# Moving the last mixes, measurements and turned probabilities of a fused two-layer graph kernel within their engines' queues

## What was changed

On GpSimd the row bias of pair 0 is dropped (VectorE makes it now), the power that ends the last two tiles' deviations comes ahead of a group of row sums, and the last low half of the values comes one place later. On ScalarE the last tanh and the high half of turned pair 4 come ahead of the first exponents, and the high half of keys 3 and that of turned probabilities 0 ahead of the second exponents. On VectorE the last two mixes come ahead of the low half of turned pair 3; adding the mix to x is parted from the measuring (`add_only`, `new_moments`), and the list of pair 3 is written out in a new order, with the shifts of the last two tiles behind the low half of turned probabilities 1.

```diff
@@ gpsimd
             values_low(1)
             inv_new_deviation(CT * LAST, CT * LAST + 2)
-            row_bias(0)
             outer_part(0)
             row_bias(1)
             outer_part(1)
@@
                 values_low(p - 1)
-                row_sums(p - 3)
                 if p == 4:
                     inv_new_deviation(CT * LAST + 2, NT)
+                row_sums(p - 3)
@@
             outer_part(NQ - 2)
-            values_low(NQ - 1)
             row_sums(NQ - 2)
             outer_part(NQ - 1)
+            values_low(NQ - 1)
             row_sums(NQ - 1)
@@ scalar
             h1T_high(3)
             values_high(2)
+            tanh_mix(LAST, 2, CT)
+            h1T_high(4)
             exponents(0, 0)
             exponents(0, 1)
-            tanh_mix(LAST, 2, CT)
-            for p in range(3, NQ - 1):
-                if p > 3:
-                    values_high(p - 1)
+            keys_high(3)
+            pT_high(0)
+            exponents(1, 0)
+            exponents(1, 1)
+            for p in range(4, NQ - 1):
+                values_high(p - 1)
                 h1T_high(p + 1)
                 exponents(p - 2, 0)
                 keys_high(p)
@@ vector
-            def add_mix(p, r0, r1):
+            def add_only(p, r0, r1):
...
                                          in1=words, op0=ALU.mult, op1=ALU.add).then_inc(x1_ready, n)
+
+            def new_moments(p, r0, r1):
+                n, last = r1 - r0, CT * p + r1
                 eng.wait_ge(x1_ready, last)
...
+            def add_mix(p, r0, r1):
+                add_only(p, r0, r1)
+                new_moments(p, r0, r1)
@@
                                   AX, ALU.max, negate=True).then_inc(mw_ready, 1)
-                if p < ROWS_ON_POOL:
+                if 1 <= p < ROWS_ON_POOL:
                     return
                 eng.wait_ge(mw_ready, p + 1)
                 eng.wait_ge(lift_ready, p + 1)
-                eng.wait_ge(row_b_ready, p)
+                wait(eng, row_b_ready, p)
                 eng.scalar_tensor_tensor(out=row_b[:, own], in0=neg_mw[:, own], scalar=s_post[:, 0:1],
                                          in1=lift[:, own], op0=ALU.mult, op1=ALU.min).then_inc(row_b_ready, 1)
@@
             keys_low(2)
             keep_values(2)
+            mix(LAST, 2)
+            mix(LAST, 3)
             h1T_low(3)
             maxima(0)
             maxima(1)
-            mix(LAST, 2)
-            mix(LAST, 3)
-            for p in range(3, NQ - 1):
-                if p >= 4:
+            h1T_low(4)
+            add_only(LAST, 2, CT)
+            keys_low(3)
+            pT_low(0)
+            keep_values(3)
+            maxima(2)
+            new_moments(LAST, 2, CT)
+            shifts(NT - 4, NT - 2)
+            for p in range(4, NQ - 1):
+                if p > 4:
                     maxima(p - 2)
-                    results(p - 4)
+                results(p - 4)
                 h1T_low(p + 1)
                 keys_low(p)
-                if p in (3, 4):
-                    shifts(2 * p + 6, 2 * p + 8)
                 pT_low(p - 3)
                 keep_values(p)
-                if p == 3:
-                    add_mix(LAST, 2, CT)
+                if p == 4:
+                    shifts(NT - 2, NT)
```

## The computation

```python
h = jnp.maximum(_layernorm(x, axis=-1), 0.0)
x = x + _L0_gnn_ref(h, ...)
h = jnp.maximum(_layernorm(x, axis=-1), 0.0)
x = x + _L1_gnn_ref(h, ...)
# layer 0
h = x @ W_sa
scores = s_left[:, None] + s_right[None, :]
e = jnp.where(adj_a != 0, jnp.exp(-jax.nn.leaky_relu(scores, 0.01)), 0.0)
attn = e / (jnp.sum(e, axis=1, keepdims=True) + 1e-05)
x_a = attn @ h
x_b = adj_b @ (x @ W_gcnb) + b_gcnb
return jax.nn.sigmoid(attn_a * x_a + attn_b * x_b)
# layer 1
query = x @ Wq.T + bq
key = x @ Wk.T + bk
value = x @ Wv.T + bv
a = jnp.where(mask, query @ key.T * scale, 0.0)
scores = (a + b + edge_encoding) * jnp.where(mask, 1.0, -1000000.0)
softmax = jax.nn.softmax(scores, axis=-1) * mask
return softmax @ value
```

## Baseline

| what | value |
|---|---|
| median of 3 runs (lowest, highest) | 245.1 us (243.83, 246.31) |
| the profiled execution's own time | 245.12 us |
| its span in the trace | 243.3 us |
| mean granted TensorE clock | 0.988 |
| TensorE matmul busy | 222.8 us (92%) |
| VectorE busy | 186.1 us (76%) |
| ScalarE busy | 158.6 us (65%) |
| GpSimd busy | 60.1 us (25%) |

### One profiled run, no edit

One profiled execution on the slowest core, in us unless ns is written; L12 is line 12 of the kernel. 1 busy time (PEld: TensorE's weight loads), 2 busy tenths in 40 slices (PEclk: granted clock), 3 DMA queues, 4 the chain that ended last, 5 costly groups with the idle time before them and its releaser, 6 DMA issues.

```text
span 243.3 us, 5347 instructions
## 1 busy us (share of the span) xinstructions
PE 222.8 (92%) x2032; PEld 193.2 (79%) x2032; DVE 186.1 (76%) x453; ACT 158.6 (65%) x303; POOL 60.1 (25%) x113
## 2 busy tenths in 40 slices
PE   0788998999999999999999999999999999769972
PEld 0657887888978878888888888888888889659960
DVE  2689596699956696679986389987699677678694
ACT  3567834899376649495753594767995655759750
POOL 2552810000006000001640001630022224356550
PEclk9999999999979999999999999999999999999998
DMA  6999299008897100175230000000000000011214
GB/s 189 323 390 369 74 317 370 7 3 253 266 347 290 58 0 3 49 298 172 39 136 0 4 0 4 0 3 0 0 3 1 3 0 4 0 44 46 74 37 157
DMA packets 20091, 26.34 MB, mean 108 GB/s; under 512 B 1888, under 2 KB 11872, under 8 KB 20064
## 3 DMA queue, kind: packets, MB, share of 16 engines
q1 hardware_dynamic: 19520, 25.72, 30.8%
q10 hardware_dynamic: 544, 0.27, 0.4%
HBM read 23.88 MB, written 2.10 MB: 107 GB/s over the span
## 4 chain that ended last, share of the span: by engine, by line
PE 77%; DVE 9%; ACT 6%; issue 3%; POOL 2%; DMA 2%; DVEq 0%; ACTq 0%; POOLq 0%
PE bank_b L1019 23%; PE bank_a L1043 11%; PE bank_a L1045 11%; PE bank_a L1047 11%; PE bank_a L967 7%; PE bank_l L967 3%; PE bank_b L967 2%; DMA e_slot<-in_gate_w 2%; PE bank_l L959 2%; PE bank_a L1181 1%; ACT adjt L644 1%; DVE adjt L1765 1%; PE bank_l L1069 1%; POOL st L583 1%; DVE adjt L1777 1%
## 5 line engine op out<-in xcount | busy, mean ns | idle before, releaser
L1045 PE MATMUL bank_a<-hd,e_hi 128*128 128x257 f16 x256 | 70.6, 276 | 0.0
L1043 PE MATMUL bank_a<-hd,e_hi 128*128 128x257 f16 x256 | 70.1, 274 | 0.0
L1047 PE MATMUL bank_a<-hd,e_lo 128*128 128x257 f16 x256 | 69.9, 273 | 0.0
L1019 PE MATMUL bank_b<-hb,adjt 128*128 128x259 f16 (+1 forms) x512 | 67.4, 276 | 0.2 <-DVE xb L1566 0.2
L1019 PEld LDWEIGHTS bank_b<-hb,adjt 128*128 128x128 bf16 x512 | 49.8, 98 | 7.7 <-DVE xb L1566 0.5
L684 ACT ACTIVATE e_hi<-e_slot 128x1024 f16<-128x1024 f32 x32 | 33.6, 1051 | 29.4 <-PE bank_a L1047 18.5
L1580 DVE SCALAR_TENSOR_TENSOR e_lo<-e_slot,e_hi 128x1024 f16<-128x1024 f32 x32 | 39.0, 1219 | 9.5 <-ACT e_hi L684 9.4
L1574 DVE SCALAR_TENSOR_TENSOR e_slot<-e_slot,adjt 128x1024 f32<-128x1024 f32 x32 | 39.0, 1218 | 9.1 <-ACT e_slot L677 9.0
L677 ACT ACTIVATE e_slot<-s_row,nbias 128x512 f32<-128x512 f32 x64 | 42.3, 709 | 0.2
L553 POOL TENSOR_TENSOR rs_all<-veb,half_neg 128x2 f32<-128x2 f32 x8 | 7.7, 959 | 90.4 <-DVE veb L1747 90.4
L1043 PEld LDWEIGHTS bank_a<-hd,e_hi 128*128 128x128 f16 x256 | 24.9, 97 | 4.1
(11 more groups left out here) (230 smaller groups left out, 371.5 us busy)
## 6 DMA issues: line engine op xcount, KB each, us to landing
adjt<-in_adj_t SPq DMA_DIRECT2D x16, 1024.0 KB, 7.5
x_all<-in_x SPq DMA_DIRECT2D x4, 512.0 KB, 5.4
out<-adjt SPq DMA_DIRECT2D x16, 128.0 KB, 1.8
adjt<-in_x SPq DMA_DIRECT2D x3, 512.0 KB, 7.9
diag<-in_adj SPq DMA_DIRECT2D x16, 64.0 KB, 3.5
adjt<-in_x SPq DMA_DIRECT2D x2, 256.0 KB, 3.8
e_slot<-in_L_gnn_W_gcnb ACTq DMA_DIRECT2D x1, 256.0 KB, 3.8
e_slot<-in_W_saT SPq DMA_DIRECT2D x1, 256.0 KB, 4.2
```

What stands on the lines that cost most here:

```text
L1019: eng.matmul(B[:, r % 2, 0:cols], adjt_block(k, j, r), hb16[:, j, part, 0:cols], start=(j == 0 and part == 0), stop=(j == NT - 1 and part ...
L1043: eng.matmul(A[:, r, 0:D + 1], high, hd16[:, j, 0, 0:D + 1], start=(j == 0), stop=False, skip_group_check=True)
L1045: eng.matmul(A[:, r, 0:D + 1], high, hd16[:, j, 1, 0:D + 1], start=False, stop=False, skip_group_check=True)
L1047: mm = eng.matmul(A[:, r, 0:D + 1], low, hd16[:, j, 0, 0:D + 1], start=False, stop=(j == NT - 1), skip_group_check=True)
```

## Timing with the edit

Faster: a run takes 1.0% less time than it did.

The changed kernel takes 242.59 us (median of 4 runs, 241.64 to 243.31) against 244.99 us of the kernel before (4 runs, 243.83 to 246.31): 2.40 us less. The ratio is 0.990, with a 95% interval of 0.9854 to 0.9946. The prediction was 242.7 us in a range of 241.3 to 245.1.

The account below looks back on a forecast made before the run. TensorE was taken to set the pace, except for stalls waiting on VectorE's low half of the turned probabilities. Removing 3.8 us, less 0.9 and 0.5, wins 2.4 us: 242.7 us, range 241.3 to 245.1.

Parts of the forecast that it names:

- the last two tiles' shifts: Layer 1's second product: its low half stood behind shifts on VectorE waiting for GpSimd's power at 216.78; TensorE wait 2.23 us.
- the waits left over: Ahead of the second product: VectorE's packed queue should leave about 0.5 us of TensorE wait, estimated from the durations before.
- measuring the last two tiles: On GpSimd: the power at 216.78 us was claimed to stand behind this measuring; no separate size given.
- ahead of the row sums: On GpSimd: issuing the power there was counted among what removes the two stalls, together 3.81 us; no separate size.
- the first low half come ahead of the keeping of values: On VectorE, before the first product: this order was counted among what removes the stalls; no separate size.
- The price of the early mixes: Two mixes (0.88 us) ahead of the fourth turned pair's low half: TensorE starts that stretch some 0.9 us later.
- what is won early is carried on to the tail: From 218.20 us on TensorE is busy for 5.00 us of 5.00, so earlier gains pass on to the tail.
- Making pair 0's row bias on VectorE: At the first exponents: claimed only to make good for the mixes' delay; no separate gain.
- The sum: Whole kernel: 3.8 us of stalls less 0.9 for the mixes less 0.5 of remaining wait, 2.4 us won.

## Review

### Why the prediction was right, and where its terms were off

- **The main cause.** The kernel became 2.4 us faster (242.59 against 244.99 us) because TensorE stands still for less in front of the first two products with the values of layer 1. Those waits were 1.58 and 2.23 us and are 0.37 and 0.95 us: 2.49 us less. A new wait of 0.59 us in front of the turn of the fifth pair's rows takes part of it, which leaves 1.90 us; from TensorE's turn of the fourth pair to the second product the trace has 1.92 us less (15.63 against 13.71). Another 0.63 us came from the tail. TensorE's own work stayed at 222.8 us.
- **The second product comes 1.28 us closer behind the first; the shifts are worth 0.94 us when moved alone.** The prediction said that the last two tiles' shifts kept the second low half of the turned probabilities waiting for GpSimd's power, and it held. With these shifts alone moved behind that low half, in the kernel before, the wait fell from 2.23 to 1.28 us and the stretch became 0.94 us shorter. The 1.28 us left had another cause. The new order as a whole takes them out, since in the changed kernel with GpSimd's power moved ahead of one subtraction no wait is left; no run took that part further. The changed kernel itself gave 0.95 us of it back, by what the waits left over show below.
- **The power stood behind GpSimd's own list, not behind the measuring.** The prediction said that it stood behind measuring the last two tiles. That had ended at 213.46 us, and the power began at 216.78, behind a row bias, a subtraction of 1.16 us and the row sums. Placing it ahead of the row sums, as the prediction counted on, gained nothing there either: in the changed kernel it ended at 214.10 us, and the shifts that use it began at 216.77.
- **The first product comes 0.64 us sooner.** With ScalarE's list alone put back to the old order 0.30 us of that is lost. The other 0.34 us belong to the VectorE and GpSimd lists together, which weren't taken apart. The wait itself fell by 1.21 us (1.58 to 0.37), but 0.59 us of it only moved ahead, to the new wait in front of the turn. The prediction also had the first low half come ahead of the keeping of values; it stood there in the kernel before as well (210.45 against 210.78 us), so that step changed nothing.
- **The price of the early mixes was put at 0.9 us, too much.** It shows as 0.59 us of wait. The turn behind it starts 0.76 us later, counted from the turn before it; the difference is that in the kernel before this turn's record began 0.16 us ahead of the end of the one before it, which no wait counts. With the mixes and the tanh put back, the stretch is only 0.34 us shorter than in the changed kernel, since the adding then waits for the late tanh, and takes 1.18 us beside a subtraction.
- **The waits left over were put at 0.5 us, and were 1.32 us (0.37 plus 0.95).** This is the step that was mis-sized most. Durations were taken from the trace of before and laid end to end, as if a VectorE instruction took the same time in any place. In its new place the adding of the last mix took 1.67 us instead of 0.68, and the shifts of two numbers per partition 1.12 us instead of 0.16, each beside a GpSimd subtraction of 1.16 us. With GpSimd's power moved ahead of one subtraction the shifts took 0.16 us, the wait of 0.95 us was gone and the stretch was 0.96 us shorter (the kernel took 240.55 us, part of which is an earlier start of that stretch in this execution). With the other subtraction moved into GpSimd's idle time as well, the added mix took 0.68 us, and the wait of 0.37 us was gone too. So VectorE's packed list by itself leaves no wait, where 0.5 us was expected, and the whole 1.32 us came from instructions that met.
- The shifts ended at 213.42 us and the subtraction beside them at 213.41, while VectorE instructions with one input in PSUM kept their durations beside the same subtraction (0.88 us for two results, 0.87 us for the low keys). By the Trainium skill, page SBUF — State Buffer, section SBUF: two separate sides, a VectorE instruction with two SBUF inputs and a GpSimd instruction that reads SBUF exclude each other, the one that starts first holding the ports for its whole length. The trace agrees, to within 0.15 us: taken back by their usual times from their ends, the added mix and the shifts would have begun 0.14 and 0.15 us before the subtraction's recorded end.
- **That what is won early is carried on to the tail was right and incomplete.** The tail itself became 0.63 us shorter. The change moves GpSimd's last subtraction one place later; in the kernel before VectorE's last row bias took 0.88 us beside it (0.24 after the change), and the product behind it waited 0.98 us (0.34 after). With that move alone the row bias took 0.25 us and the wait was 0.35 us. The prediction listed no effect of this line.
- **Making pair 0's row bias on VectorE was held only to make good for the mixes' delay.** There is more in it, since on GpSimd, beside the mixes, two calls of the row bias took 1.24 us where 0.70 to 0.75 us is the usual figure for two in the traces. No run took this line back alone, so its own worth stays open.
- **The sum came out right by luck, because its errors cancel.** In waits, 0.3 us too much for the mixes, 0.8 us too little for the waits left over, 0.6 us of tail left out: together 0.1 us.

### What to carry to other kernels

When instructions are moved in an engine's list, look not only at what they wait for but at what runs beside them in the new place: a VectorE instruction with both inputs in SBUF took here up to seven times its time (1.12 against 0.16 us) beside a GpSimd instruction that reads SBUF, and the profile books the whole of it as busy. Place long GpSimd instructions where VectorE has work that reads PSUM, or where GpSimd would idle; a swap of two GpSimd calls was worth 0.96 us in the trace, half as much as the 1.92 us that the change won in the same stretch. And measure edits of half a microsecond by distances within the trace, since whole executions scatter by more.

### What the runs showed of the hardware that had not been expected

- **The exclusion works both ways.** In the changed kernel a GpSimd instruction on two numbers per partition (L594) took 0.64 us at 208.45 beside the added mix, where the next of its kind took 0.20 us at 214.07; it ended at 209.09 us, the added mix at 209.03. With ScalarE's list put back, another such instruction (L597) took 0.68 us at 208.60 in place of 0.20, beside the added mix of 208.54 to 209.22. In each case a very short instruction was drawn out to about the end of the other.
- **TensorE's clock can fall soon after a wait, in one execution and not in another.** In the profiled execution with the tail's edit alone, TensorE idled for 2.24 us ahead of the product at 217.59, worked on at the full level until about 219 us, and then ran at the lower level until about 222. The windows of that trace give for each stretch its length, the busy us of each engine, the granted clock and the DMA's share and rate:

```profile
216.00:218.00 2.00, 0.41 (x4) 0.38 (x5) 1.21 (x4) 1.12 (x4) 0.93 (x2) 1.00 0.01 4
218.00:220.00 2.00, 2.00 (x16) 1.63 (x15) 1.97 (x7) 1.73 (x4) 1.22 (x4) 0.73 0.03 8
220.00:222.00 2.00, 2.00 (x11) 1.43 (x10) 0.22 (x1) 0.73 (x3) 1.48 (x4) 0.50 0.40 131
222.00:224.00 2.00, 2.00 (x25) 1.84 (x24) 1.71 (x4) 1.37 (x6) 0.00 (x0) 0.92 0.00 0
```

A granted clock of 0.50 is the level of 1.2 GHz, of 1.00 that of 2.4 GHz. From the product at 217.59 to the next at 224.11 this took 6.52 us, where the kernel before took 4.85 (218.17 to 223.02) at 1.00 throughout, after a wait of 2.23 us. That the wait brought the clock down is not shown, only that it came before. The ten executions of the kernel with the tail's edit fall into two groups: four of 243.06 to 243.91 us with a mean granted clock of 0.995 to 0.997, six of 245.21 to 245.59 us with 0.989 to 0.991. Only one of the ten was profiled in detail, so it is not shown that the other five of the second group had their fall in the same place.
